# Other places for the steps in the order tables of a fused feed-forward, attention and feed-forward kernel

**Profiler page.** One profiled execution on the slowest core, in us unless ns is written; L12 is line 12 of the kernel. 1 busy time (PEld: TensorE's weight loads), 2 busy tenths in 40 slices (PEclk: granted clock), 3 DMA queues, 4 the chain that ended last, 5 costly groups with the idle time before them and its releaser, 6 DMA issues.

```text
span 789.4 us, 13780 instructions
## 1 busy us (share of the span) xinstructions
PE 761.5 (96%) x4730; PEld 645.3 (82%) x4730; DVE 650.9 (82%) x1668; ACT 578.0 (73%) x1025; POOL 70.1 (9%) x105
## 2 busy tenths in 40 slices
PE   3999999999999999999999999999999999999997
PEld 3788887888888878888888887898888887887886
DVE  5768897988699869988699886998878898989755
ACT  5798766767678677875777766876768875757985
POOL 1001100101010000101010010110101110000000
PEclk9999999999999999999999999999999999999999
DMA  8003000000210001100011000100000000000001
GB/s 250 28 1 134 1 2 1 1 1 1 55 54 1 1 2 53 55 1 0 2 54 54 1 1 12 51 20 2 1 27 28 1 1 1 12 17 28 27 27 54
DMA packets 10918, 21.02 MB, mean 27 GB/s; under 512 B 2512, under 2 KB 4192, under 8 KB 10848
## 3 DMA queue, kind: packets, MB, share of 16 engines
q1 hardware_dynamic: 9904, 18.04, 6.9%
q10 hardware_dynamic: 944, 2.10, 0.8%
HBM read 11.75 MB, written 8.39 MB: 26 GB/s over the span
## 4 chain that ended last, share of the span: by engine, by line
PE 82%; DVE 10%; ACT 5%; issue 2%; DMA 1%; DVEq 0%; ACTq 0%
PE bank L1071 28%; PE bank L1091 26%; PE bank L1125 11%; PE bank L1048 5%; PE bank L1080 5%; PE bank L1110 4%; PE bank L1059 3%; ACT r L699 2%; DVE r2l L897 2%; DVE xn L878 2%; DVE ffn L905 1%; DVE bn L864 1%; DMA fc_in<-in_L_ffn_w_fc_dram 1%; DVE hid L926 1%; DVE xl L885 1%
## 5 line engine op out<-in xcount | busy, mean ns | idle before, releaser
L1091 PE MATMUL bank<-projT,r2h 128*128 128x256 f32 x1024 | 254.1, 287 | 0.3 <-DVE r2l L897 0.3
L1091 PE MATMUL bank<-projT,r2l 128*128 128x256 f32 x1024 | 247.0, 279 | 0.0
L897 DVE TENSOR_TENSOR r2l<-r,r2h 128x512 fp32r<-128x512 f32 x256 | 174.8, 688 | 63.1 <-ACT r L709 62.4
L699 ACT ACTIVATE r<-bank,fc_scale 128x512 f32<-128x512 f32 x256 | 156.1, 688 | 96.1 <-PE bank L1080 94.0
L1091 PEld LDWEIGHTS bank<-projT,r2h 128*128 128x128 f32 x1024 | 192.5, 188 | 18.2 <-issue 13.1
L1071 PE MATMUL bank<-xh,fcT 128*128 128x512 f32 x512 | 203.6, 398 | 1.4 <-ACT proj_row L683 1.3
L1071 PE MATMUL bank<-xl,fcT 128*128 128x512 f32 x512 | 202.5, 396 | 0.0
L1091 PEld LDWEIGHTS bank<-projT,r2l 128*128 128x128 f32 x1024 | 192.6, 188 | 2.6
L709 ACT ACTIVATE r<-r 128x512 f32<-128x512 f32 x256 | 162.0, 633 | 8.1
L706 ACT ACTIVATE r2h<-r 128x512 fp32r<-128x512 f32 x256 | 160.3, 626 | 0.0
L1071 PEld LDWEIGHTS bank<-xh,fcT 128*128 128x128 f32 x512 | 96.2, 188 | 22.5 <-ACT proj_row L683 1.7
(11 more groups left out here) (119 smaller groups left out, 951.6 us busy)
## 6 DMA issues: line engine op xcount, KB each, us to landing
out_dram<-X SPq DMA_DIRECT2D x32, 256.0 KB, 2.2
X<-in_L_attn_x_dram SPq DMA_DIRECT2D x15, 512.0 KB, 5.5
proj_in<-in_L_ffn_w_proj_dram ACTq DMA_DIRECT2D x1, 1024.0 KB, 10.6
X<-in_L_attn_x_dram ACTq DMA_DIRECT2D x1, 512.0 KB, 5.4
fc_in<-in_L_ffn_w_fc_dram SPq DMA_DIRECT2D x1, 512.0 KB, 6.5
fc_in<-in_L_ffn_w_fc_dram ACTq DMA_DIRECT2D x1, 512.0 KB, 7.8
X<-in_L_attn_Wc_dram SPq DMA_DIRECT2D x1, 512.0 KB, 4.9
X<-in_L_attn_W_dram SPq DMA_DIRECT2D x1, 256.0 KB, 8.8
```

The costliest lines, as they stand in the source:

```text
L699: nc.scalar.activation(r[t % QUAD][:, :], work[s.bank][:, :], ACT.Relu, scale=fc_scale[:, s.j:s.j + 1]).then_inc(relu_done, 1)
L897: nc.vector.tensor_tensor(r2l[t % R2][:, :], r[t % QUAD][:, :], r2h[t % R2][:, :].bitcast(F32), ALU.subtract).then_inc(r2l_done, 1)
L1091: last = nc.tensor.matmul(acc[c // 2][:, (c % 2) * D:(c % 2 + 1) * D], half[t % R2][:, c * P:(c + 1) * P], projT[:, s.j, :], start=(s.j == ...
```

**Old kernel.**

| what | value |
| --- | --- |
| time, median of 3 (lowest, highest) | 790.53 us (790.46, 790.67) |
| the profiled execution's own time | 791.13 us |
| its span in the trace | 789.4 us |
| TensorE busy | 761.5 us (96%) |
| VectorE busy | 650.9 us (82%) |
| ScalarE busy | 578.0 us (73%) |
| granted TensorE clock, mean | 0.998 |
| chain that ended last | TensorE 82%, VectorE 10%, ScalarE 5% |
| `relu` on ScalarE (L699), mean | 688 ns |
| VectorE's `Y` step of a mix (L962), mean | 480 ns |

**Computes.**

```python
x = x + 0.5 * ffn(layernorm(x))
x = x + attn(layernorm(x))
x = x + 0.5 * ffn(layernorm(x))
# ffn: signs of the weights (ternary, scaled), and a low-rank addition
h = bitlinear(x, w_fc) + gate * (x @ v.T @ fast_b.T @ u.T)
out = bitlinear(relu(h) ** 2, w_proj)
# attn: scores, running softmax average over the tokens, output product
h = tanh(x @ W1.T + b1); s = h @ w2.T + b2; e = exp(s - max(s))
ctx = cumsum(e * x) / cumsum(e)
out = tanh(concat(ctx, x) @ Wc.T + bc)
```

**Modification.** Only the places in the table `SLOTS` are others; no step is added or removed, and the computation is the same. The steps of the tiles (`up`, `visit`, `relu`, `square`, `down`) keep their places. The core of the diff:

```diff
 "first":
...
-        -26.6: [("signs", "A", 0, 1), ("load", "A", 0, 0), ("signs", "A", 0, 2), ("factors", "A", 0, 1)],
-        -25.9: [("fetch", "A", 0, 2)],
-        -25.6: [("warm", "A", 0, 4)],
-        -25.3: [("warm", "A", 0, 6)],
-        -24.6: [("signs", "A", 0, 3)],
-        -23.6: [("weights", "A", 0, 1)],
...
+        -36.3: [("signs", "A", 0, 1)],
+        -35.3: [("signs", "A", 0, 2)],
+        -34.6: [("load", "A", 0, 1)],
+        -33.9: [("weights", "A", 0, 1)],
+        -30.6: [("load", "A", 0, 0), ("warm", "A", 0, 6)],
+        -30.3: [("warm", "A", 0, 4)],
+        -28.9: [("factors", "A", 0, 1)],
+        -28.6: [("signs", "A", 0, 3)],
+        -27.9: [("factors", "A", 0, 2)],
+        -27.6: [("fetch", "A", 0, 2)],
+        -26.9: [("load", "A", 1, 0)],
...
-        17.4: [("turn", "B", 0, 0)],
+        16.1: [("turn", "B", 0, 0)],
...
         18.4: [("turn", "A", 1, 1)],
...
-        32.1: [("mix", "C", 0, 5), ("mix", "C", 0, 6)],
-        32.4: [("mix", "C", 0, 7)],
-        32.7: [("total", "C", 0, 0)],
+        32.4: [("mix", "C", 0, 5), ("mix", "C", 0, 6), ("load", "A", 2, 1), ("mix", "C", 0, 7)],
+        33.4: [("total", "C", 0, 0)],
...
 "full":
...
-        21.4: [("mix", "C", 1, 5)],
-        22.7: [("z", "D", 0, 1)],
-        23.4: [("turn", "A", 3, 0)],
-        24.1: [("mix", "C", 1, 6)],
-        24.4: [("mix", "C", 1, 7)],
+        21.1: [("z", "D", 0, 1)],
+        21.7: [("norm", "A", 3, 0)],
+        24.4: [("turn", "A", 3, 0), ("mix", "C", 1, 5), ("mix", "C", 1, 6), ("mix", "C", 1, 7)],
         26.4: [("total", "C", 1, 0)],
...
 "last":
...
-        18.4: [("norm", "D", 0, 1), ("turn", "B", 2, 0)],
-        18.7: [("mix", "C", 1, 4), ("mix", "C", 1, 5)],
-        19.4: [("stats", "B", 2, 1), ("turn", "D", 0, 1)],
-        20.4: [("mix", "C", 1, 6), ("mix", "C", 1, 7)],
-        20.7: [("total", "C", 1, 0), ("spread", "C", 1, 0)],
+        18.7: [("mix", "C", 1, 4), ("turn", "B", 2, 0)],
+        19.1: [("mix", "C", 1, 5)],
+        19.4: [("turn", "D", 0, 1)],
+        20.1: [("stats", "B", 2, 1), ("mix", "C", 1, 6), ("mix", "C", 1, 7)],
+        21.4: [("total", "C", 1, 0), ("norm", "B", 2, 1)],
```

**Effect.** Change in run time: -0.87%.

The kernel after the change takes 783.66 us (median of 5, 783.5 to 783.95), beside 790.62 us for the kernel before (790.46 to 790.7, 5 runs): 6.96 us less, ratio 0.9913 with a 95% interval of 0.9899 to 0.9926. The profiled execution took 783.64 us, with a span of 781.9 us. Nothing about the work has changed: 13,780 instructions in both, and the granted TensorE clock is 0.999 beside 0.998.

What follows compares the result with a forecast made beforehand. The prediction took TensorE to bound the kernel. It summed 3.6 + 1.9 + 1.1 - 0.8 = 5.8 us saved, discounted to 5.3 us, and forecast 785.2 us, between 783.3 and 788.2 us.

Steps and rivals of the forecast that it cites:

- TensorE bounds the kernel, and only waits can be removed: Whole kernel: TensorE idles 22.8 us in all, otherwise streams with hardly a gap; the change removes waits, no work.
- Under 0.3 us in the start: Start, before the first turn: only the second weight block moves ahead of the warm-up products; under 0.3 us expected.
- Six mixes, 0.6 us each, 3.6 us saved: Mixes straight behind a quad, waiting for a relu: six of seven places cured, 6 x 0.6 = 3.6 us saved.
- three mixes standing together as the strongest danger: At 24.4 in full parts: VectorE work delays `r2l` or `yl`, 1.5 us wait in each of five, about 792.5 us.
- Two totals, 1.9 us: Two of three `total` products waiting for `yl` get down products between last mix and total: 1.9 us saved.
- The turn's wait of 1.1 us goes, as the B turn moves further away: Turn's wait on `xnTl`: 1.1 us probably goes, as the B turn moves from 17.4 to 16.1.
- 0.8 us for new waits: Allowance, no place named: 0.8 us counted against the gains for waits the new order would bring.

**Why the prediction came out right, and which of its steps did not hold.**

The prediction was 785.2 us, between 783.3 and 788.2 us; measured were 783.66 us. The side and the size were right. But two of the reasons it gave, put to the test alone, gave no time, so a part of the agreement is luck.

**The main cause.** TensorE runs nearly without a gap, and the change removes waits from it. (Gains "by the visits" are differences of the start times of the 64 visits, the low-rank products, which stand at the same places of the work in all kernels.) The largest part is 3.0 us, five times 0.60 us, one in each full part: a mix placed straight behind a quad waited 0.54 us for the relu of the quad's first tile, and after the change a turn stands between. But moving only the turn and the mixes 6 and 7 left the time at 790.71 us beside 790.66 us, as the `total` product behind them then waited 0.52 us for `yl`, the low half of the attention's sum that it reads, in every one of those parts. The gain appears only when mix 5 stands there too: with it the kernel took 788.52 us and the total's wait was gone, because mix 5 gives TensorE 1.4 us of work while its two steps on VectorE bring `yl` only 0.7 us later. Next in size are 1.1 us at the first B turn, 0.9 us at the total of the last part, 0.9 us in four short waits of 0.22 to 0.25 us that TensorE's own rows hide, and 0.5 us at the mixes and the total of the first part. When the mixes, the turn and the totals were moved in the kernel before, together with the norms that stood in their way, that gave 4.2 us of the 7.0 us (786.46 us); the cause of the rest is read from traces only.

**"TensorE bounds the kernel, and only waits can be removed"**: held. Its listed waits fell from 22.7 us to 17.2 us, and 13,780 instructions stayed 13,780.

**"Under 0.3 us in the start"**: held. With the old order of the start the kernel after took 783.73 us, beside 783.66 us. The 0.54 us by which the two traces differ there is mostly the landing of the first transfers in one execution.

**"Six mixes, 0.6 us each, 3.6 us saved"**: the waits for the relu went as said, from seven to one, and the size per full part was exact. The step that failed is the silent one behind it, that a wait removed is time saved. In the kernel before, `yl` was ready 0.18 us before the total that needs it. With the turn put in the gap, VectorE has the turn's two `xl` steps (1.3 us) to do ahead of the steps that lead to `yl`, and can begin them only when the turn's first copy on ScalarE is done. So `yl` came 7.28 us behind the first relu instead of 6.27 us, and with two mixes behind the turn the total had to wait for it: no time was saved in the full parts. The prediction named three mixes standing together as the strongest danger; the runs show that the third is what keeps the gain.

**"Two totals, 1.9 us"**: mis-sized. These are the waits of 1.0 us for `yl` in the first and in the last part. The last part's gave 0.94 us. The first part's wait fell from 0.98 us to 0.16 us, but the next quad took 0.92 us back, most of it in new waits. Moved alone, the first total waited 1.33 us instead of 0.98 us, because its `yl` then stood behind a norm of 1.4 us in VectorE's list.

**"The turn's wait of 1.1 us goes, as the B turn moves further away"**: it went (1.09 us by the visits), and the distance was not the reason. The B turn moved without its norms swapped the wait of 1.05 us on `xnTl` for one of 1.42 us on `xn`; with the two norms placed ahead of it too, the 1.10 us were won.

**"0.8 us for new waits"**: about right in size: it is the 0.92 us just named, in the first full part. Not in the sum at all were the short waits, 0.9 us in four full parts, the greater part of the 1.5 us by which the kernel came out below 785.2 us. Another 0.36 us lies in one quad of the last part, of which the weight-load rows show 0.2 us as a wait of the `crest` product; the rest is open.

**What to carry to other kernels.**

When every engine runs its part of one list, a step's place is a place on all of them: before moving it, read what stands ahead of it on ScalarE and VectorE, and ask when the next product's operand will be ready in the new order. A removed wait is time saved only if that operand comes earlier too, and here it came 1.0 us later. A transpose put into a gap also puts its copies on ScalarE and its low halves on VectorE in front of everything that is listed behind them, and where those copies must wait (3.24 us when the mixes came first), the whole engine does. Look for waits of TensorE in its weight-load rows too, for a wait of about the overlap of two records shows only there; but leave out of the count the 0.36 us that stand there behind every visit anyway.

**What the runs showed of the hardware.**

An engine that reaches an instruction which is not ready keeps everything behind it: ScalarE sat idle for 3.24 us at the `xh` copies with squares ready to run, and one change of order by two lines cost 11.6 us. The Trainium skill, page "Trainium Architecture — The Big Picture", section "Inside one NeuronCore", says that each engine has its own instruction stream and meets the others only at semaphores; this trace agrees in that VectorE and TensorE ran on while ScalarE sat idle.

Between two TensorE products on the same kind of operand the pace was 0.12 us for 256 columns and 0.23 us for 512, while the records say 0.28 us and 0.39 us. The busy time of TensorE thus fell by only 2.1 us (761.5 to 759.4 us) where the span fell by 7.5 us, and it cannot be read as a measure of what is left.
